# Decays of the scan moved to SBUF, one scan for a pair of states, and the freed PSUM banks given to the mixers and to the experts' output

## The chip, the core and the metric

One Trainium2 chip, one of its cores, one launch. The time is device microseconds (us) of that core. Five engines work side by side and each runs its own instructions strictly in order: PE (TensorE, matrix products), ACT (ScalarE, functions of one input), DVE (VectorE, elementwise work and scans), POOL (GpSimd, elementwise work and indirect DMAs) and SP, which here only starts DMAs. They wait for each other by semaphores. SBUF is the working memory of 128 partitions; PSUM is a smaller memory of eight banks, each one tile of 128 x 512 f32, into which PE writes. POOL touches no PSUM in this kernel.

## The reference, cut to what matters

Two layers work on 8 sequences of 512 tokens with 256 features. Layer 0 is a Mamba mixer, then a mixture of 16 experts (4 chosen for each token) and a shared expert. Layer 1 is a simpler state-space mixer ("SSM" below), then 8 experts (2 chosen). A layer norm stands behind each. The heart of the Mamba mixer is a recurrence over time, for each of 512 channels and 16 states:

```
dA = jnp.exp(d_t[..., None] * A)
h = h * dA + d_t[..., None] * B_t[:, None, :] * x_t[..., None]
y_t = jnp.sum(h * C_t[:, None, :], axis=-1)
```

The SSM mixer has the same recurrence for 256 channels and 16 states with a decay that doesn't depend on time.

## The kernel before, in words

**Mixers.** `MIXERS` gives the order of 8 Mamba mixers and 8 SSM mixers, one of each for a sequence. A sequence is laid out with channels on the partitions and the 512 time steps along a row. A Mamba mixer is cut into 32 *units*; a unit is one block of 128 channels and a pair of states, so two recurrences of 512 steps. An SSM mixer has 16 such units.

**One Mamba unit** passes four engines:

- POOL, `scan_input`, L748: the input of both recurrences, delta times x times B, 128 x 1024, into `ub`, a ring of four units in SBUF.
- ACT, `decays`, L838: the decays exp(delta * A) of one state each, 128 x 512, into the PSUM banks `da0` and `da1`. ACT writes a bank again once DVE is through with it (`bank_free`).
- DVE, `scan`, for each of the two states: L1059 scans `da` and `ub` into `da`, L1063 multiplies `da` by `c_rows` (C sent to all partitions) into `ub`. So each of the four instructions has one input in PSUM and one in SBUF.
- POOL, `add_pair`, L756, adds the two halves of the unit in `ub`; PE, L1304, sums four units into the bank `y_ps`; DVE takes that away at L1072 to L1078.

In the order of POOL, the input of unit k+1 stands just ahead of the addition of unit k-1, so between the ends of two units on DVE, POOL has one addition and one input to do. The input of a unit waits until PE has read the unit four before it (`reduced`).

**One SSM unit** has no multiplication and no addition: ACT copies the constant decay into a `da` bank (L842), DVE scans `da` and `ub` into `ub` (L1057), and PE sums both halves (L1312).

**Around the units.** Projections, transposes and small matrix products of the mixers all go through one PSUM bank, `mix`: PE fills it (`mix_filled`), DVE or ACT empties it (`mix_drained`), and only then PE fills it again. The convolution (L1009, L1014), SiLU (L1222) and softplus (L1228) of the next mixer stand between the units of the present one.

**Experts.** `SUBS` is a list of small pieces of expert work. For each, PE computes gate and up into one of three banks `gu_ps`, ACT takes the tanh (L858), DVE gates (L1026, L1033), PE transposes and multiplies into one bank `o_ps` (L1470, L1477), and ACT (L851) or DVE (L1043) copies that into `yo`, a ring of three tiles that is stored to DRAM. POOL scatters the tokens to the experts (L790) and gathers the results (L806) by indirect DMAs; DVE adds the gathered rows (L1204).

**Order.** `merged()` puts mixer pieces and expert pieces in one list, `ORDER`, by a table of costs and by what must be done first. Every engine walks that list, so the list is the order of each engine's instructions. `UNIT`, `MIX` and `BANK_O` number the units, the uses of `mix` and the uses of `o_ps`; those numbers are what the semaphores are compared with.

The PSUM banks before: `da` two, `y_ps` one, `mix` one, `o_ps` one, `gu_ps` three.

## Time and profile before

| | |
|---|---|
| median of three runs | 3686.34 us (3684.25 to 3689.5) |
| profiled execution: its time, its span | 3696.3 us, 3694.5 us |
| mean granted TensorE clock | 0.829 of full speed |
| PE busy | 2633.4 us, 71% |
| DVE busy | 2281.7 us, 62% |
| POOL busy | 1635.5 us, 44% |
| ACT busy | 1261.8 us, 34% |

The span is the profiled part of one execution; the execution's own time is 1.8 us longer. No engine is busy all the time: the work hands over from engine to engine. The eight Mamba mixers take up 2003 us of the span, by the stretches from their first to their last scan: 72 to 239, 250 to 534, 556 to 765, 776 to 1090, 1117 to 1335, 1506 to 1806, 1828 to 2045 and 2294 to 2588 us. The SSM mixers stand between and behind them, up to 3405 us, and expert work alone is left after that.

### The profile page before, as it was taken

How to read it: one execution, taken by the hardware profiler on the slowest of the kernel's cores; microseconds unless marked ns; L12 is line 12 of the kernel's file. 1: busy time of each engine (PE TensorE's matmuls, PEld its weight loads, DVE VectorE, ACT ScalarE, POOL GpSimd, SP SyncE). 2: the span in 40 equal slices, each digit the busy share in tenths (PEclk: the TensorE clock that was granted, in tenths of full speed). 3: DMA queues.
4: the chain of work that ended last, by engine and by line, in shares of the span. 5: the costliest groups of instructions: out<-in, count | busy, mean ns of one | idle time of the engine just before them, and what ended most of it. 6: DMA issues, size and time to landing. Idle time of an engine off the chain costs nothing.

```text
span 3694.5 us, 33044 instructions
## 1 busy us (share of the span) xinstructions
PE 2633.4 (71%) x8218; PEld 1428.9 (39%) x8218; DVE 2281.7 (62%) x3764; ACT 1261.8 (34%) x2468; POOL 1635.5 (44%) x1063
## 2 busy tenths in 40 slices
PE   3555675654677657877757688857778869797876
PEld 1124343322445424453424433533435333343544
DVE  4977558774557775686697645677555545545232
ACT  2242243241244332442433234334332434423222
POOL 2755346455345454453465542465443253433010
PEclk6567886866888878898878898879989879988898
DMA  8122552113556324685542354665645566666576
GB/s 281 52 75 82 182 174 69 64 51 125 182 175 196 111 66 149 202 263 171 181 136 98 129 181 141 222 200 187 224 164 177 176 193 212 209 225 228 185 266 221
DMA packets 318043, 611.99 MB, mean 166 GB/s; under 512 B 35360, under 2 KB 163488, under 8 KB 317728
## 3 DMA queue, kind: packets, MB, share of 16 engines
q1 hardware_dynamic: 299424, 559.53, 46.7%
q0 software_dynamic: 18432, 50.36, 4.1%
q8 instruction: 70, 1.15, 0.1%
q14 instruction: 117, 0.96, 0.1%
HBM read 509.08 MB, written 100.66 MB: 165 GB/s over the span
## 4 chain that ended last, share of the span: by engine, by line
PE 33%; DVE 21%; issue 15%; DMA 10%; POOL 9%; ACT 3%; SPq 2%; DVEq 0%; POOLq 0%; ACTq 0%
PE gu_ps L1457 8%; DVE da L1059 7%; PE o_ps L1477 4%; DMA gu_w<-gu_in 4%; POOL ub L748 4%; PE mix L1293 4%; PE y_ps L1312 4%; POOL xs_dram L790 3%; PE gu_ps L1450 3%; DVE ub L1063 2%; PE y_ps L1304 2%; DVE r L1204 2%; DMA ys_dram<-yo 2%; POOL gat L806 2%; PE gu_ps L1426 1%
## 5 line engine op out<-in xcount | busy, mean ns | idle before, releaser
L748 POOL TENSOR_TENSOR ub<-u_buf,b_rows 128x1024 f32<-128x1024 f32 x256 | 605.1, 2364 | 566.0 <-PE y_ps L1304 416.8
L1457 PE MATMUL gu_ps<-gu_w,tx 128*128 128x352 f32 (+1 forms) x1604 | 725.9, 579 | 48.9 <-DMA gu_w<-gu_in 48.1
L1059 DVE TENSOR_TENSOR_SCAN da<-da,ub 128x512 f32<-128x512 f32 x512 | 625.6, 1222 | 134.6 <-ACT da L838 92.4
L1304 PE MATMUL y_ps<-ub,par 128*128 128x512 f32 x512 | 365.0, 814 | 446.8 <-POOL ub L756 237.7
L838 ACT ACTIVATE da<-delta,par 128x512 f32<-128x512 f32 x512 | 345.5, 691 | 467.3 <-DVE ub L1063 466.8
L756 POOL TENSOR_TENSOR ub<-ub 128x512 f32<-128x512 f32 x256 | 326.7, 1276 | 347.3 <-DVE ub L1063 346.9
L1477 PE MATMUL o_ps<-dn_w,tx 88*128 88x256 f32 (+1 forms) x1604 | 440.4, 399 | 51.5 <-issue 49.5
L1026 DVE SCALAR_TENSOR_TENSOR tanh_f<-tanh_f,gu_ps 128x256 f32<-128x256 f32 (+1 forms) x497 | 188.4, 379 | 464.6 <-ACT tanh_f L858 463.5
L865 ACT COPY tx<-gu_ps 128x512 f32<-128x512 f32 (+1 forms) x426 | 218.4, 513 | 591.4 <-PE gu_ps L1434 380.1
L1477 PEld LDWEIGHTS o_ps<-dn_w,tx 88*128 88x128 f32 (+1 forms) x1604 | 317.3, 201 | 236.9 <-issue 183.1
L1457 PEld LDWEIGHTS gu_ps<-gu_w,tx 128*128 128x128 f32 x1604 | 304.1, 211 | 221.0 <-issue 125.0
L1057 DVE TENSOR_TENSOR_SCAN ub<-da,ub 128x512 f32<-128x512 f32 x256 | 297.6, 1205 | 113.8 <-ACT da L842 96.6
L1063 DVE TENSOR_TENSOR ub<-da,c_rows 128x512 f32<-128x512 f32 x512 | 353.6, 691 | 22.2 <-DMA c_rows<-bc_dram 4.7
L1304 PEld LDWEIGHTS y_ps<-ub,par 128*128 128x128 f32 x512 | 110.1, 243 | 608.5 <-POOL ub L756 203.7
L806 POOL DMA_INDIRECT gat<-ys_dram,slots x192 | 184.3, 960 | 324.3 <-DMA ys_dram<-yo 188.9
L1426 PE MATMUL gu_ps<-par,h 128*88 128x128 f32 (+1 forms) x802 | 171.6, 298 | 200.9 <-DVE h L1033 200.9
L858 ACT ACTIVATE tanh_f<-gu_ps 128x256 f32<-128x256 f32 (+1 forms) x497 | 178.1, 359 | 359.8 <-PE gu_ps L1450 222.1
L1312 PE MATMUL y_ps<-ub,par 128*16 128x512 f32 x512 | 266.4, 652 | 18.8 <-DVE ub L1057 18.8
L790 POOL DMA_INDIRECT xs_dram<-xg,slots x192 | 187.1, 975 | 209.1 <-DVE slots L1195 156.6
L1426 PEld LDWEIGHTS gu_ps<-par,h 128*88 128x88 f32 (+1 forms) x802 | 97.4, 140 | 404.8 <-issue 387.5
L851 ACT COPY yo<-o_ps 128x256 f32<-128x256 f32 x302 | 111.9, 371 | 398.0 <-PE o_ps L1477 256.4
L1450 PE MATMUL gu_ps<-xgT,gu_w 128*128 128x256 f32 x768 | 194.7, 404 | 49.2 <-DMA gu_w<-sgu_in 41.2
(137 smaller groups left out, 3133.4 us busy)
## 6 DMA issues: line engine op xcount, KB each, us to landing
dn_w<-dn_in SPq DMA_DIRECT2D x401, 256.0 KB, 3.5
gu_w<-gu_in SPq DMA_DIRECT2D x198, 512.0 KB, 5.1
gu_w<-gu_in SPq DMA_DIRECT2D x203, 352.0 KB, 4.3
xs<-xs_dram SPq DMA_DIRECT2D x302, 128.0 KB, 3.5
ys_dram<-yo SPq DMA_DIRECT2D x302, 128.0 KB, 3.3
b_rows<-bc_dram SPq DMA_DIRECT2D x64, 512.0 KB, 5.5
c_rows<-bc_dram SPq DMA_DIRECT2D x64, 512.0 KB, 5.8
gu_w<-sgu_in SPq DMA_DIRECT2D x48, 512.0 KB, 4.2
```

The costliest lines, as they stand in the source:

```text
L748: nc.gpsimd.tensor_tensor(ub[:, v % UNIT_RING], src.to_broadcast([P, 2, L]), rows[what][:, slot], ALU.mult).then_inc(bx_done, 1)
L756: nc.gpsimd.tensor_tensor(x[:, 0], x[:, 0], x[:, 1], ALU.add).then_inc(paired, 1)
L790: nc.gpsimd.indirect_dma_start(xs_dram[layer][g % 2], bass.IndirectOffsetOnAxis(ap=slots[layer][:, g, at:at + 1], axis=0), xg[:, MIXER_NO[ ...
L838: nc.scalar.activation(da[j][:], delta[:, c], ACT.Exp, scale=neg_a[:, c, s:s + 1]).then_inc(da_done, 1)
L1059: link(nc.vector.tensor_tensor_scan(da[j][:], da[j][:], x, 0.0, ALU.mult, ALU.add))
L1063: nc.vector.tensor_tensor(x, da[j][:], rows["c"][:, slot, j], ALU.mult).then_inc(bank_free, 1)
L1304: nc.tensor.matmul(y_ps[:], ident, ub[:, v % UNIT_RING, 0], start=(k % 4 == 0), stop=(k % 4 == 3)).then_inc(reduced, 1)
L1312: nc.tensor.matmul(y_ps[0:NST, :], onecol[:, NST - 1 - st:2 * NST - 1 - st], ub[:, v % UNIT_RING, j], start=(k == 0 and j == 0), stop=(k = ...
L1426: last = nc.tensor.transpose(bank[0:n, j * P:(j + 1) * P], h[:, no % H_RING, j * n:(j + 1) * n], ident)
L1450: last = nc.tensor.matmul(bank[:, which * D:(which + 1) * D], w[:, lo:lo + P], xgT[:, k, s.n * D:(s.n + 1) * D], start=(k == 0), stop=(k = ...
L1457: last = nc.tensor.matmul(bank[:, 0:n], tx[:, (first - 2) % TX_RING, 1, k], w[:, k * n:(k + 1) * n], start=(k == 0), stop=(k == KD - 1))
L1477: last = nc.tensor.matmul(o_ps[:, 0:D], tx[0:rows_n, (i - 1) % TX_RING, 0, j], w[0:rows_n, j * D:(j + 1) * D], start=(s.first and j == 0), ...
```

## The change

`ORDER` stays as it is. The decays of Mamba go into a tile `da` in SBUF that holds two units (a unit being both states in a row, 1024 values). Since one instruction now scans both states in a row, the decay at the first step of the second state is a zero, written once by POOL; ACT writes only the other 511 values of the second state. DVE does one scan of 1024 in place in `ub` and one multiplication of 1024 in place in `ub`. ACT may write a unit's decays when the unit two before it has been scanned (`scanned`). For the SSM, ACT's copies are gone: DVE reads the constant decay from the parameters in SBUF, repeated along the row. `unit_done` counts whole units, where `bank_free` counted states. The two PSUM banks that this frees are a second `mix` and a second `o_ps`, used in turn, each with its own semaphore; `gu_ps` keeps three. Where a wait on the single `mix` had also covered a tile that another piece reads, a wait of its own is added. The part of SBUF kept for POOL's DMA descriptors is set to 8192 bytes in a partition.

The core of the diff (the renamed waits in the pieces of the mixers are left out):

```diff
+MIX_BANKS, DA_RING = 2, 2
...
+def mamba_unit(b, k):
+
+    return MAMBA_NO[b] * UM + k
...
+        da = sb("da", [P, DA_RING, 2, L])
...
-        da = [ps(f"da{i}") for i in range(2)]
-        y_ps, mix, o_ps = ps("y_ps"), ps("mix"), ps("o_ps")
+        y_ps, o_ps = ps("y_ps"), [ps(f"o_ps{i}") for i in range(2)]
+        mix_ps = [ps(f"mix{i}") for i in range(MIX_BANKS)]
         gu_ps = [ps(f"gu_ps{i}") for i in range(BANKS)]
...
-        mix_filled, mix_drained = sem("mix_filled"), sem("mix_drained")
+        mix_filled = sem("mix_filled")
+        mix_drained = [sem(f"mix_drained{i}") for i in range(MIX_BANKS)]
...
-        down_done, o_drained = sem("down_done"), sem("o_drained")
+        down_done, o_drained = sem("down_done"), [sem(f"o_drained{i}") for i in range(2)]
...
+        def out_taken(i):
+
+            return o_drained[BANK_O[i] % 2], BANK_O[i] // 2 + 1
...
+        def mix_at(p):
+            return mix_ps[MIX[p] % MIX_BANKS]
+
+        def drained(p):
+
+            return mix_drained[MIX[p] % MIX_BANKS]
+
+        def uses(p):
+
+            return MIX[p] // MIX_BANKS + 1
...
+            nc.gpsimd.memset(da[:, :, 1, 0:1], 0.0)
...
-                pool.wait_ge(bank_free, units_scanned(v))
+                pool.wait_ge(unit_done, v + 1)
                 x = ub[:, v % UNIT_RING]
                 nc.gpsimd.tensor_tensor(x[:, 0], x[:, 0], x[:, 1], ALU.add).then_inc(paired, 1)
...
-            def decays(kind, b, k):
-                v = UNIT[kind, b, k]
-                if kind == "m":
-                    act.wait_ge(delta_done, 2 * MAMBA_NO[b] + 1 + (k // 4 == CB - 1))
+            def decays(b, k):
+                m = mamba_unit(b, k)
+                act.wait_ge(delta_done, 2 * MAMBA_NO[b] + 1 + (k // 4 == CB - 1))
+                act.wait_ge(scanned, max(m - DA_RING + 1, 0))
+                c = (k // 4) % 4
                 for j in range(2):
-                    n = state_bank(v, j)
-                    act.wait_ge(bank_free, max(n - 1, 0))
-                    if kind == "m":
-                        c, s = (k // 4) % 4, 8 * (k // 16) + 2 * (k % 4) + j
-                        nc.scalar.activation(da[j][:], delta[:, c], ACT.Exp,
-                                             scale=neg_a[:, c, s:s + 1]).then_inc(da_done, 1)
-                    else:
-                        c, s = k % 2, 2 * (k // 2) + j
-                        nc.scalar.copy(da[j][:], decay[:, c, s:s + 1].to_broadcast([P, L])).then_inc(da_done, 1)
+                    s = 8 * (k // 16) + 2 * (k % 4) + j
+                    nc.scalar.activation(da[:, m % DA_RING, j, j:], delta[:, c, j:], ACT.Exp,
+                                         scale=neg_a[:, c, s:s + 1]).then_inc(da_done, 1)
...
-                    nc.scalar.copy(yo[:, n % YO_RING], o_ps[:, 0:D]).then_inc(o_drained, 1)
+                    bank = BANK_O[i - 3] % 2
+                    nc.scalar.copy(yo[:, n % YO_RING], o_ps[bank][:, 0:D]).then_inc(o_drained[bank], 1)
...
-                    decays("m", p[1], p[2])
-                elif name == "su" and p[2] < US:
-                    decays("s", p[1], p[2])
+                    decays(p[1], p[2])
...
-            def scan(kind, b, k):
-                v = UNIT[kind, b, k]
+                    last.then_inc(o_drained[bank], 1)
+
+            def scan(b, k):
+                v, m = UNIT["m", b, k], mamba_unit(b, k)
+                x = ub[:, v % UNIT_RING]
+                dve.wait_ge(da_done, 2 * (m + 1))
+                dve.wait_ge(bx_done, v + 1)
+                nc.vector.tensor_tensor_scan(flat(x), flat(da[:, m % DA_RING]), flat(x), 0.0, ALU.mult,
+                                             ALU.add).then_inc(scanned, 1)
+                dve.wait_ge(scanned, m + 1)
+                half, slot = k // 16, k % 4
+                dve.wait_ge(rows_loaded["c", slot], 16 * ROWS_NO["rows", ("m", b), half, "c", slot])
+                nc.vector.tensor_tensor(x, x, rows["c"][:, slot], ALU.mult).then_inc(unit_done, 1)
+
+            def scan_ssm(b, k):
+                v = UNIT["s", b, k]
+                dve.wait_ge(bx_done, v + 1)
                 for j in range(2):
-                    n = state_bank(v, j)
-                    dve.wait_ge(da_done, n + 1)
-                    if j == 0:
-                        dve.wait_ge(bx_done, v + 1)
-                    x = ub[:, v % UNIT_RING, j]
-                    if kind == "s":
-                        nc.vector.tensor_tensor_scan(x, da[j][:], x, 0.0, ALU.mult, ALU.add).then_inc(bank_free, 1)
-                        continue
-                    link(nc.vector.tensor_tensor_scan(da[j][:], da[j][:], x, 0.0, ALU.mult, ALU.add))
-                    half, slot = k // 16, k % 4
-                    if j == 0:
-                        dve.wait_ge(rows_loaded["c", slot], 16 * ROWS_NO["rows", ("m", b), half, "c", slot])
-                    nc.vector.tensor_tensor(x, da[j][:], rows["c"][:, slot, j], ALU.mult).then_inc(bank_free, 1)
+                    x, s = ub[:, v % UNIT_RING, j], 2 * (k // 2) + j
+                    last = nc.vector.tensor_tensor_scan(x, decay[:, k % 2, s:s + 1].to_broadcast([P, L]), x, 0.0,
+                                                        ALU.mult, ALU.add)
+                last.then_inc(unit_done, 1)
...
-                pe.wait_ge(mix_drained, MIX[p])
-
-            def project(w, lo, src, blocks, rows_n=P):
+                pe.wait_ge(drained(p), MIX[p] // MIX_BANKS)
...
-                    pe.wait_ge(bank_free, units_scanned(v))
+                    pe.wait_ge(unit_done, v + 1)
...
+                    out = o_ps[out_no(i - 2) % 2]
                     if s.first:
-                        pe.wait_ge(o_drained, out_no(i - 2))
+                        pe.wait_ge(o_drained[out_no(i - 2) % 2], out_no(i - 2) // 2)
...
-    nc = bacc.Bacc("TRN2", target_bir_lowering=False, num_devices=1)
+    nc = bacc.Bacc("TRN2", target_bir_lowering=False, num_devices=1, dynamic_dma_scratch_size=8192)
```

What it does to the order of instructions, at three places. First DVE in the first Mamba mixer, from the end of one group of channels (`y<-y_ps,z_g`) to the next `z_g`, before; the words in brackets are the semaphores that the instruction waits for, and the scan prints under the name SCALAR_TENSOR_TENSOR:

```order
161 L1078 TENSOR_TENSOR y<-y_ps,z_g 128x512 [waits mix_drained,dve_step]
162 L1059 SCALAR_TENSOR_TENSOR da<-da,ub 128x512 [waits bx_done,da_done]
163 L1063 TENSOR_TENSOR ub<-da,c_rows 128x512 [waits c_loaded2,dve_step]
164 L1059 SCALAR_TENSOR_TENSOR da<-da,ub 128x512 [waits da_done]
165 L1063 TENSOR_TENSOR ub<-da,c_rows 128x512 [waits dve_step]
166 L1059 SCALAR_TENSOR_TENSOR da<-da,ub 128x512 [waits bx_done,da_done]
167 L1063 TENSOR_TENSOR ub<-da,c_rows 128x512 [waits c_loaded3,dve_step]
168 L1059 SCALAR_TENSOR_TENSOR da<-da,ub 128x512 [waits da_done]
169 L1063 TENSOR_TENSOR ub<-da,c_rows 128x512 [waits dve_step]
170 L1240 SCALAR_TENSOR_TENSOR z_g<-z_g,mix 128x512 [waits z_tanh]
```

The same place of DVE in the changed kernel:

```order
109 L1095 TENSOR_TENSOR y<-y_ps,z_g 128x512 [waits mix_drained0,dve_step]
110 L1066 SCALAR_TENSOR_TENSOR ub<-da,ub 128x1024 [waits bx_done,da_done]
111 L1071 TENSOR_TENSOR ub<-ub,c_rows 128x1024 [waits c_loaded2,scanned]
112 L1066 SCALAR_TENSOR_TENSOR ub<-da,ub 128x1024 [waits bx_done,da_done]
113 L1071 TENSOR_TENSOR ub<-ub,c_rows 128x1024 [waits c_loaded3,scanned]
114 L1262 SCALAR_TENSOR_TENSOR z_g<-z_g,mix 128x512 [waits z_tanh]
```

Four instructions of a unit became two of twice the length, all of whose inputs lie in SBUF. Then ACT at the passage from the fifth Mamba mixer to the first SSM mixer, before:

```order
738 L838 ACTIVATE da<-delta,par 128x512 [waits bank_free]
739 L915 ACTIVATE z_g<-mix 128x512 [waits y_drained,mix_filled]
740 L842 COPY da<-par 128x512 [waits bank_free] x4
741 L924 ACT_TABLE_LOAD [waits ln_done_mixer]
742 L924 ACTIVATE rstd<-mv,eps_b 128x4 [waits stat_done_mixer]
```

And in the changed kernel:

```order
740 L851 ACTIVATE da<-delta,par 128x511
741 L927 ACTIVATE z_g<-mix 128x512 [waits y_drained,mix_filled]
742 L934 ACT_TABLE_LOAD [waits ln_done_mixer]
743 L934 ACTIVATE rstd<-mv,eps_b 128x4 [waits stat_done_mixer]
```

The SSM copies with their waits are gone from ACT, and the second decay of a Mamba unit waits for nothing of its own. Last, PE at its start, where it fills `mix` for the first convolutions, before:

```order
1 L1293 MATMUL mix<-x_in,par 128x512 [waits mix_drained,x_loaded0,prep_dve,par_loaded]
2 L1293 MATMUL mix<-x_in,par 128x512
3 L1293 MATMUL mix<-x_in,par 128x512 [waits x_loaded0,mix_drained]
4 L1293 MATMUL mix<-x_in,par 128x512
5 L1293 MATMUL mix<-x_in,par 128x512 [waits x_loaded0,mix_drained]
```

And in the changed kernel:

```order
1 L1315 MATMUL mix<-x_in,par 128x512 [waits mix_drained0,x_loaded0,prep_dve,par_loaded]
2 L1315 MATMUL mix<-x_in,par 128x512
3 L1315 MATMUL mix<-x_in,par 128x512 [waits x_loaded0,mix_drained1]
4 L1315 MATMUL mix<-x_in,par 128x512
5 L1315 MATMUL mix<-x_in,par 128x512 [waits x_loaded0,mix_drained0]
```

Nothing moved here; the second filling no longer waits for the first to be emptied.

## Rows read from the trace of the kernel before

**Rows 1.** Page, the chain of work that ended last, shares by engine.
```profile
PE 33%; DVE 21%; issue 15%; DMA 10%; POOL 9%; ACT 3%; SPq 2%; DVEq 0%; POOLq 0%; ACTq 0%
```

**Rows 2.** Waits, whole span: who waited for whom, us in total, times, longest.
```profile
ACT da L838 <- DVE ub L1063: 466.8, 266, 11.2
DVE tanh_f L1026 <- ACT tanh_f L858: 463.5, 208, 12.7
...
DVE front_t L1009 <- PE mix L1293: 115.8, 28, 14.9
...
DVE ub L1057 <- ACT da L842: 96.6, 36, 9.4
DVE da L1059 <- ACT da L838: 92.4, 36, 7.9
```

**Rows 3.** Windows of the eight Mamba mixers: stretch, length, each engine's busy us.
```profile
72.00:239.00 167.00, 88.84 (x106) 26.91 (x107) 142.25 (x161) 56.76 (x82) 114.27 (x65) 0.59 0.18 64
...
sum 2003.00, PE 1310.70 PEld 748.63 DVE 1460.14 ACT 689.22 POOL 1040.03; mean PE 163.84 PEld 93.58 DVE 182.52 ACT 86.15 POOL 130.00
```

**Rows 4.** Lines by form: count, busy us, mean ns, idle before and its releasers.
```profile
L1059 DVE TENSOR_TENSOR_SCAN da<-da,ub 128x512 f32<-128x512 f32 x512 | 625.6, 1222 | 134.6 <-ACT da L838 92.4 <-POOL ub L748 41.7
L748 POOL TENSOR_TENSOR ub<-u_buf,b_rows 128x1024 f32<-128x1024 f32 x256 | 605.1, 2364 | 566.0 <-PE y_ps L1304 416.8 <-DMA b_rows<-bc_dram 147.9
...
L1063 DVE TENSOR_TENSOR ub<-da,c_rows 128x512 f32<-128x512 f32 x512 | 353.6, 691 | 22.2 <-DMA c_rows<-bc_dram 4.7
...
L756 POOL TENSOR_TENSOR ub<-ub 128x512 f32<-128x512 f32 x256 | 326.7, 1276 | 347.3 <-DVE ub L1063 346.9
...
L1057 DVE TENSOR_TENSOR_SCAN ub<-da,ub 128x512 f32<-128x512 f32 x256 | 297.6, 1205 | 113.8 <-ACT da L842 96.6 <-POOL ub L748 16.3
```

**Rows 5.** Timeline of DVE, 66 to 76 us: start, duration, line, operation, tiles.
```profile
70.04 1.90 DVE L1228 SCALAR_TENSOR_TENSOR delta<-delta,front_t 128x512 f32<-128x512 f32 x1 [6.00 <-ACT front_t L906]
72.04 1.23 DVE L1059 TENSOR_TENSOR_SCAN da<-da,ub 128x512 f32<-128x512 f32 x1
...
75.78 1.22 DVE L1059 TENSOR_TENSOR_SCAN da<-da,ub 128x512 f32<-128x512 f32 x1
```

**Rows 6.** Timeline of POOL, 66 to 80 us.
```profile
69.05 2.34 POOL L748 TENSOR_TENSOR ub<-u_buf,b_rows 128x1024 f32<-128x1024 f32 x1 [3.66 <-DMA b_rows<-bc_dram]
72.75 2.34 POOL L748 TENSOR_TENSOR ub<-u_buf,b_rows 128x1024 f32<-128x1024 f32 x1 [1.36 <-DMA b_rows<-bc_dram]
```

**Rows 7.** Timeline of DVE, 1426 to 1446 us.
```profile
1426.22 0.68 DVE L1222 SCALAR_TENSOR_TENSOR xc<-front_t 128x512 f32<-128x512 f32 x1
...
1436.54 7.58 DVE L1222 SCALAR_TENSOR_TENSOR xc<-front_t 128x512 f32<-128x512 f32 x1
```

**Rows 8.** Timeline of POOL, 1426 to 1446 us.
```profile
1426.31 1.43 POOL L790 DMA_INDIRECT xs_dram<-xg,slots  x1 [0.30 <-issue]
...
1436.63 2.35 POOL L748 TENSOR_TENSOR ub<-xp,c_rows 128x1024 f32<-128x1024 f32 x1
...
1441.22 2.34 POOL L748 TENSOR_TENSOR ub<-xp,c_rows 128x1024 f32<-128x1024 f32 x1
```

**Rows 9.** Lines by form: one operation of DVE at two widths.
```profile
L1026 DVE SCALAR_TENSOR_TENSOR tanh_f<-tanh_f,gu_ps 128x256 f32<-128x256 f32 x294 | 121.8, 414 | 344.0 <-ACT tanh_f L858 343.4
...
L1026 DVE SCALAR_TENSOR_TENSOR tanh_f<-tanh_f,gu_ps 128x176 f32<-128x176 f32 x203 | 66.6, 328 | 120.7 <-ACT tanh_f L858 120.1
```

**Rows 10.** Timeline of POOL, 366 to 380 us, two inputs an addition apart.
```profile
372.31 2.35 POOL L748 TENSOR_TENSOR ub<-u_buf,b_rows 128x1024 f32<-128x1024 f32 x1
...
375.83 2.33 POOL L748 TENSOR_TENSOR ub<-u_buf,b_rows 128x1024 f32<-128x1024 f32 x1
```

**Rows 11.** Timeline of POOL, 1336 to 1352 us, where an SSM mixer begins.
```profile
1338.62 2.34 POOL L748 TENSOR_TENSOR ub<-xp,b_rows 128x1024 f32<-128x1024 f32 x1
...
1345.53 2.34 POOL L748 TENSOR_TENSOR ub<-x2T,b_rows 128x1024 f32<-128x1024 f32 x1
```

**Rows 12.** Timeline of DVE, 1336 to 1352 us, the first scan of that mixer.
```profile
1341.22 2.33 DVE L1057 TENSOR_TENSOR_SCAN ub<-da,ub 128x512 f32<-128x512 f32 x2
```

More of the change, by code:

```diff
@@ L869, in piece @@
                 name = p[0]
+                mix = mix_at(p) if p in MIX else None
                 if name == "f":
@@ L1003, in _, with convolve @@
             dve.wait_ge(prep_dve, 3)
-            def convolve(b, m):
+            def convolve(p):
+                b, m = p[1:]
+                mix = mix_at(p)
                 dve.wait_ge(mix_filled, MIX["in", b, m] + 1)
@@ L1038, in experts @@
                     dve.wait_ge(weighted, RT_NO[0, b] + 1)
+                    bank = BANK_O[i - 3] % 2
                     for t in range(2):
@@ L1109, in route @@
                 if i == 0:
+                    p = ("rt", layer, b, 0)
+                    mix = mix_at(p)
                     width = e if layer else e + 1
@@ L1159, in dispatch @@
                 if i == 0:
+                    p = ("dsp", layer, g, 0)
+                    mix = mix_at(p)
                     dve.wait_ge(mix_filled, MIX["dsp", layer, g, 0] + 1)
@@ L1211, in piece @@
                 name = p[0]
+                mix = mix_at(p) if p in MIX else None
                 if name == "f":
@@ L1216, in piece @@
                     if m < CB:
[L1217 removed]
+                        convolve(p)
                     if m >= 1:
@@ L1323, in piece @@
                 name = p[0]
+                mix = mix_at(p) if p in MIX else None
                 if name == "f":
@@ L1330, in piece @@
                     pe.wait_ge(x_loaded[no % 2], 16 * (no // 2 + 1))
-                    project(w_in, m * P, [x_in[:, no % 2, k] for k in range(KD)], KD).then_inc(mix_filled, 1)
+                    project(mix, w_in, m * P, [x_in[:, no % 2, k] for k in range(KD)], KD).then_inc(mix_filled, 1)
                 elif name == "xpj":
@@ L1335, in piece @@
                     pe.wait_ge(silu_done, MAMBA_NO[b] * CB + CB)
-                    project(w_x, 0, [xc[:, k] for k in range(CB)], CB, XD).then_inc(mix_filled, 1)
+                    project(mix, w_x, 0, [xc[:, k] for k in range(CB)], CB, XD).then_inc(mix_filled, 1)
                 elif name == "dt":
@@ L1348, in piece @@
                     fill(p)
-                    project(w_in, DI + c * P, [x_in[:, MAMBA_NO[b] % 2, k] for k in range(KD)], KD).then_inc(mix_filled, 1)
+                    project(mix, w_in, DI + c * P, [x_in[:, MAMBA_NO[b] % 2, k] for k in range(KD)], KD).then_inc(mix_filled, 1)
                 elif name == "out":
@@ L1392, in piece @@
                     if m == 0:
-                        pe.wait_ge(mix_drained, MIX["ctr", b, KD - 1] + 1)
-                    project(w_pin, m * P, [x2T[:, b % 2, k] for k in range(KD)], KD).then_inc(mix_filled, 1)
+                        pe.wait_ge(drained(("ctr", b, KD - 1)), uses(("ctr", b, KD - 1)))
+                    project(mix, w_pin, m * P, [x2T[:, b % 2, k] for k in range(KD)], KD).then_inc(mix_filled, 1)
                 elif name == "sdl":
@@ L1469, in experts @@
                         for t in range(2):
-                            last = nc.tensor.matmul(o_ps[:, t * D:(t + 1) * D], h[:, no % H_RING, t * P:(t + 1) * P],
+                            last = nc.tensor.matmul(out[:, t * D:(t + 1) * D], h[:, no % H_RING, t * P:(t + 1) * P],
                                                     w[:, (s.q % 2) * D:(s.q % 2 + 1) * D],
@@ L1476, in experts @@
                         for j in range(2):
-                            last = nc.tensor.matmul(o_ps[:, 0:D], tx[0:rows_n, (i - 1) % TX_RING, 0, j],
+                            last = nc.tensor.matmul(out[:, 0:D], tx[0:rows_n, (i - 1) % TX_RING, 0, j],
                                                     w[0:rows_n, j * D:(j + 1) * D], start=(s.first and j == 0),
```

86 lines of the change are left out of this document (42 added, 44 removed).

## The prediction, made before the changed kernel had run

> **What bounds the kernel now.** I read the chain of waits first. No engine holds it: PE has a third, DVE a fifth, the rest is spread [rows 1]. So the kernel is bounded by hand-overs, and a change is worth what it does to them. The list of waits says which they are [rows 2]. ACT stood 466.8 us before its decays until DVE had emptied a bank, and ACT runs in order, so the experts' tanh stands behind that; DVE stood 463.5 us for those tanhs, 92.4 and 96.6 us for decays, and 115.8 us for PE to fill `mix` again for the convolution. Third, the windows [rows 3]: in the eight Mamba mixers DVE is busy 1460 of 2003 us and POOL 1040. These two carry the units, and together they are busy for longer than the stretches last (2500 against 2003 us). They can do so only because they work at the same time. The rest of this text turns on whether they still can.
>
> **What the timelines show of two SBUF inputs.** Softplus, L1228, reads two SBUF tiles. At 70.04 us it began while POOL's L748 ran from 69.05 to 71.39, and it ended at 71.94 [rows 5, 6]: 1.90 us, where 512 columns take DVE 0.69 in L1063 [rows 4]. Taken from the end of POOL's instruction it is 0.55. The scan right behind it (one input in PSUM) began at 72.04, took its usual 1.23, and POOL's next L748 ran across its end unhindered. L1222, two SBUF inputs again, takes 0.68 beside POOL's indirect DMAs, but 7.58 us at 1436.54: POOL then ran three L748, from 1436.63 to 1443.56, and the instruction ended 0.56 behind the third [rows 7, 8]. I went through all 32 L1222 and 16 L1228: each that overlaps elementwise work of POOL for more than a moment is longer, and none of L1059, L1063 or L1057 is. So an instruction of DVE with both inputs in SBUF and an elementwise one of POOL exclude each other, and today the scans escape since `da` is in PSUM.
>
> The Trainium skill, page "SBUF — State Buffer", section "SBUF: two separate sides", has this as a port pair that DVE (with two SBUF inputs, or in a two-port mode) and GpSimd share as an exclusive lock: who starts first has it for the whole instruction. By that rule alone the longest wait would be one POOL instruction, and the term for mixer starts below would be nothing (3823 us). The row with 7.58 us disagrees on that point, and I go by the row.
>
> **The change, part by part.**
>
> *Instructions of a unit.* From the first scan of one unit to that of the next with nothing between is 3.74 us (72.04 to 75.78) [rows 5], of four instructions of 1222 and 691 ns twice [rows 4]. Doubling a width doesn't double the time: L1026 takes 414 ns at 256 columns and 328 at 176 [rows 9], so 1.075 ns a column and 139 ns fixed. One scan of 1024 is then 2 x 1222 - 139 = 2305 ns (2444 if nothing is saved), one multiplication 2 x 691 - 139 = 1243 ns (1382). Sum some 3.52 us with hand-overs: 0.22 less on each of 256 units, **-56 us**; ends 0 and -70.
>
> *Exclusion in Mamba.* Now both DVE instructions of a unit have two SBUF inputs and both of POOL's are elementwise on SBUF. POOL's pair, one addition and one input, takes 3.52 us (372.31 to 375.83) [rows 10], so a unit takes at least 3.52 + 3.52 = 7.04 us; the first mixer now runs at 5.2 us a unit (167 us for 32) [rows 3]. The addition of unit k can only start when unit k is multiplied, and it and the next input must be through before the next scan: POOL's 3.52 us have to fit in the gap between two units. A gap longer than that (DVE does other work or waits) hides them; a shorter one grows to it. From DVE's timeline I read the 31 gaps of each mixer. 141 of the 248 are under 3.5 us (25, 14, 22, 13, 22, 10, 21, 14 by mixer) and sum to 136 us; the other 107 sum to 896. Growth: 141 x 3.5 - 136 = **+358 us**. The ends: 0, if the lock doesn't bind the scan; 894 us (8 x 31 x 3.6) if no gap hid anything, which the long gaps exclude.
>
> *Exclusion in SSM.* The decay read from SBUF makes L1057 such an instruction too. POOL has one input of 2.35 a unit. About 23 of the 120 gaps between units are shorter; they grow by **+35 us** (ends 0 and 128 x 2.35 = 301).
>
> *Starts of mixers.* POOL writes several units ahead without a break, in an SSM mixer four from 1338.62 to 1347.87 [rows 11]; the first scan now comes at 1341.22 in the middle of it [rows 12] and would come behind it, 6.7 us later. Some starts are hidden by the end of the mixer before, so I take 3 of those 6.7 for 16 mixers: **+50 us** (0 to 107).
>
> *What is saved in waits.* ACT has two units of room and no copies in SSM, so the 92.4 and 96.6 us for decays go; of the 115.8 for the convolution the second `mix` bank gives back about half, 58. Sum 247 [rows 2]. Part of it lies in gaps that POOL fills anyway, a fifth by the lengths of the gaps: **-200 us**. The 463.5 us for the tanh I leave as they are: ACT itself stands for gate and up of PE when its decays don't hold it. If half of them went too the saving would be 430. Ends 0 and -430. What is late next behind the removed waits is the lock.
>
> *At nothing:* the second `o_ps` (DVE and PE hardly stand before it), POOL's one memset, the 511-wide decay, and the added waits of PE for tiles (what they name was also covered by the single bank; behind them on PE stand the units' sums). These cost a fraction of a us each if they came out uncovered.
>
> Sum: -56 + 358 + 35 + 50 - 200 = +187 us on the profiled execution's 3696.3, 3883 us. That one lies 10 us above the median, so 3686.3 + 187 = **3873 us**.
>
> **Rivals.**
>
> *No exclusion for scans (faster).* The lock might concern only the operations seen above, not a scan or an in-place multiplication. Then nothing grows: -56 - 200 = -256, 3430 us. It decides from the point where an L1066 runs beside an L748 at 2.3 us. For it: no row shows a scan with two SBUF inputs. Against: the cause in the rows is where the inputs lie, and two different lines of DVE show it.
>
> *The gains reach further and cancel it.* With ACT free, the tanhs come early and long gaps shrink: the full -430 would give 3686 - 56 + 443 - 430 = 3643; I put this case at 3650 to 3770, centre 3720. For it: DVE idles 543 of the 2003 us in Mamba. Against: a gap can't shrink below 3.5 us any more, and DVE held by the lock delays the gates on which PE waits.
>
> *The lock and none of the gains.* What ACT and PE give back is taken by waits of the same gaps: -56 + 358 + 35 + 50 = +387, and some 50 more where gates and additions behind a held scan make PE late: 4123 us, case 3980 to 4200. For it: gap and wait are the same time counted twice in part.
>
> **Chances.** Forecast (3770 to 3980) 0.54, no exclusion 0.10, cancelled 0.17, no gains 0.19. The range 3680 to 4100 leaves out the first rival and the outer parts of the others, about 0.2. A difference under 0.2% (7 us) can't be told from none here. Faster: 0.10 and 0.05 of the cancelled case, 0.15; same 0.02; slower 0.83.
>
> **What the profile after would show.** L1066 and L1071 at means well over 2.3 and 1.24 us, in steps that end just behind an L748 or L756 of POOL; if they have those durations, the exclusion is wrong. The eight Mamba stretches at 7 us a unit or more, the first grown from 167 to about 235 us, those with long gaps least. ACT's wait before its decays mostly gone, DVE's wait for them at nearly nothing. SSM stretches nearly unchanged. If the first mixer grows and the total doesn't, the savings were too small in my sum; if SSM stretches grow like Mamba's, the starts and the lock there were.

## The result: 7% slower, and the profile after

| | before | changed |
|---|---|---|
| median of four runs each, on one chip | 3685.3 us | 3945.25 us (3938.8 to 3950.15) |
| ratio, 95% interval | | 1.0707 (1.0682 to 1.0731) |
| profiled execution's span | 3694.5 us | 3940.8 us |
| mean granted TensorE clock | 0.829 | 0.809 |

The change costs 260 us; 187 were forecast. The page of the changed kernel, its busy times and then the shares of the chain of waits by engine:

```profile
PE 2625.3 (67%) x8218; PEld 1445.3 (37%) x8218; DVE 2709.2 (69%) x3252; ACT 1118.7 (28%) x2212; POOL 2041.1 (52%) x1064
...
PE 25%; DVE 24%; issue 21%; POOL 13%; DMA 9%; ACT 3%; SPq 1%; DVEq 0%; POOLq 0%; ACTq 0%
```

DVE issues 512 instructions fewer and is booked as busy for 428 us more; POOL does the same work and is booked for 406 us more. The chain [rows 1] moved from PE (33 to 25%) to POOL (9 to 13%), DVE (21 to 24%) and "issue" (15 to 21%). The granted clock is a little lower too, but PE's busy time didn't grow with it (2625 us, 2633 before). Where the time is, the lines of the changed kernel say (columns as in [rows 4]):

```profile
L761 POOL TENSOR_TENSOR ub<-u_buf,b_rows 128x1024 f32<-128x1024 f32 x256 | 764.7, 2988 | 476.6 <-PE y_ps L1326 319.8 <-DMA b_rows<-bc_dram 155.5
L1066 DVE TENSOR_TENSOR_SCAN ub<-da,ub 128x1024 f32<-128x1024 f32 x256 | 754.3, 2946 | 143.8 <-ACT da L851 84.7 <-POOL ub L761 58.9
L1071 DVE TENSOR_TENSOR ub<-ub,c_rows 128x1024 f32<-128x1024 f32 x256 | 535.8, 2093 | 9.7 <-DMA c_rows<-bc_dram 0.9
L769 POOL TENSOR_TENSOR ub<-ub 128x512 f32<-128x512 f32 x256 | 468.9, 1831 | 379.0 <-DVE ub L1071 379.0
...
L1078 DVE TENSOR_TENSOR_SCAN ub<-par,ub 128x512 f32<-128x512 f32 x256 | 390.8, 1571 | 34.2 <-POOL ub L761 34.2
```

L761, L1066, L1071, L769 and L1078 are the input, the scan, the multiplication, the addition and the SSM scan. The shortest L1066 takes 2.26 us and the shortest L1071 1.22; their means are 2.95 and 2.09. POOL's pair went from 2.36 and 1.28 us [rows 4] to 2.99 and 1.83. All four are longer than their own work, by 0.5 to 0.9 us. How that comes about stands in the timeline. DVE of the changed kernel in its first mixer, 72 to 101 us (start, duration):

```profile
84.10 3.35 DVE L1066 TENSOR_TENSOR_SCAN ub<-da,ub 128x1024 f32<-128x1024 f32 x1
87.48 3.19 DVE L1071 TENSOR_TENSOR ub<-ub,c_rows 128x1024 f32<-128x1024 f32 x1
90.60 3.34 DVE L1066 TENSOR_TENSOR_SCAN ub<-da,ub 128x1024 f32<-128x1024 f32 x1
93.97 3.19 DVE L1071 TENSOR_TENSOR ub<-ub,c_rows 128x1024 f32<-128x1024 f32 x1
```

and POOL of the same kernel in the same window:

```profile
85.26 4.33 POOL L761 TENSOR_TENSOR ub<-u_buf,b_rows 128x1024 f32<-128x1024 f32 x1
89.55 2.24 POOL L769 TENSOR_TENSOR ub<-ub 128x512 f32<-128x512 f32 x1
91.75 4.32 POOL L761 TENSOR_TENSOR ub<-u_buf,b_rows 128x1024 f32<-128x1024 f32 x1
```

Follow the ends: scan 87.45, input 89.59, multiplication 90.67, addition 91.79, scan 93.94, input 96.07. They take turns. Each is recorded from a start that lies before the other engine's end, and ends about its own length behind that end: from one end to the next pass 2.14, 1.08, 1.12 and 2.15 us. A unit takes 6.50 us (84.10 to 90.60), where it took 3.74 with nothing between [rows 5]; the mean of this mixer went from 5.2 to 6.75 us a unit.

The windows of the eight Mamba mixers, as in [rows 3] but at their new places:

```profile
72.00:288.00 216.00, 83.03 (x106) 25.37 (x106) 207.40 (x98) 55.21 (x82) 190.67 (x65) 0.58 0.14 49
...
sum 2262.00, PE 1339.64 PEld 770.92 DVE 1813.38 ACT 675.57 POOL 1394.34; mean PE 167.46 PEld 96.36 DVE 226.67 ACT 84.45 POOL 174.29
```

2003 us became 2262: 259 us, more than the span grew by (246). All that lies outside these stretches became 13 us shorter. The window of the eighth mixer before (2294 to 2588 us) lies somewhat too early: its first scan starts at 2307 us and its last product ends at 2595. From the first scan to the last product the stretches grew by 49, 32, 29, 32, 42, 12, 42 and 23 us, 261 in all: least in the sixth, where 21 of the 31 gaps of DVE between units were longer than 3.5 us, and most in the first, where 6 were.

Last the waits of the changed kernel, to be held against [rows 2]:

```profile
DVE tanh_f L1038 <- ACT tanh_f L869: 436.2, 190, 12.4
...
PE y_ps L1326 <- POOL ub L769: 382.2, 84, 40.3
...
ACT da L851 <- DVE ub L1066: 307.9, 69, 14.1
...
DVE ub L1066 <- ACT da L851: 84.7, 52, 9.2
...
DVE front_t L1021 <- PE mix L1315: 73.2, 10, 14.5
```

ACT's wait before its decays fell from 466.8 to 307.9 us and DVE's for the convolution from 115.8 to 73.2. DVE's wait for Mamba decays, which I expected to vanish, is 84.7 us after 92.4. The bank had never been what made them late. The longest of these waits in the kernel before, 190 to 201 us, first the timeline of ACT and then that of DVE:

```profile
197.83 0.58 ACT L888 COPY front_t<-mix 48x512 f32<-48x512 f32 x1 [9.17 <-PE mix L1293]
198.31 1.30 ACT L838 ACTIVATE da<-delta,par 128x512 f32<-128x512 f32 x2
...
199.03 1.23 DVE L1059 TENSOR_TENSOR_SCAN da<-da,ub 128x512 f32<-128x512 f32 x1 [7.87 <-ACT da L838]
```

ACT stood 9.17 us for PE to fill `mix`, and the decays, behind that copy in ACT's order, came late by it. Of the 92 us, the last thing that ACT had itself waited for was the decay bank in 0.7; in most of the rest it was PE, for `mix` or for the experts. In the changed kernel PE accounts for 61 of the 84.7 us in the same way, and the room for decays for hardly any.

### The profile page after: what moved, and what is told of

It is laid out like the page before. It is cut to its first block, busy times and chain, and to the rows that moved or that the text cites. A ratio compares the mean times of both kernels' runs of the same rounds, so it can differ in the third digit from the quotient of the medians.

```text
span 3940.8 us, 32223 instructions
## 1 busy us (share of the span) xinstructions
PE 2625.3 (67%) x8218; PEld 1445.3 (37%) x8218; DVE 2709.2 (69%) x3252; ACT 1118.7 (28%) x2212; POOL 2041.1 (52%) x1064
## 4 chain that ended last, share of the span: by engine, by line
PE 25%; DVE 24%; issue 21%; POOL 13%; DMA 9%; ACT 3%; SPq 1%; DVEq 0%; POOLq 0%; ACTq 0%
DVE ub L1066 10%; PE gu_ps L1485 7%; POOL ub L761 5%; PE o_ps L1506 4%; POOL xs_dram L803 4%; DMA gu_w<-gu_in 3%; POOL ub L769 2%; PE mix L1315 2%; PE gu_ps L1478 2%; PE y_ps L1334 2%; DVE r L1225 2%; POOL gat L819 2%; PE y_ps L1326 2%; DVE ub L1078 2%; DVE ub L1071 2%
## 5 line engine op out<-in xcount | busy, mean ns | idle before, releaser
L761 POOL TENSOR_TENSOR ub<-u_buf,b_rows 128x1024 f32<-128x1024 f32 x256 | 764.7, 2988 | 476.6 <-PE y_ps L1326 319.8
L1066 DVE TENSOR_TENSOR_SCAN ub<-da,ub 128x1024 f32<-128x1024 f32 x256 | 754.3, 2946 | 143.8 <-ACT da L851 84.7
L1485 PE MATMUL gu_ps<-gu_w,tx 128*128 128x352 f32 (+1 forms) x1604 | 747.3, 594 | 58.8 <-DMA gu_w<-gu_in 57.9
L769 POOL TENSOR_TENSOR ub<-ub 128x512 f32<-128x512 f32 x256 | 468.9, 1831 | 379.0 <-DVE ub L1071 379.0
L1071 DVE TENSOR_TENSOR ub<-ub,c_rows 128x1024 f32<-128x1024 f32 x256 | 535.8, 2093 | 9.7 <-DMA c_rows<-bc_dram 0.9
L851 ACT ACTIVATE da<-delta,par 128x512 f32<-128x512 f32 (+1 forms) x512 | 338.4, 715 | 308.0 <-DVE ub L1066 307.9
L1078 DVE TENSOR_TENSOR_SCAN ub<-par,ub 128x512 f32<-128x512 f32 x256 | 390.8, 1571 | 34.2 <-POOL ub L761 34.2
L819 POOL DMA_INDIRECT gat<-ys_dram,slots x192 | 213.3, 1111 | 306.9 <-DMA ys_dram<-yo 187.5
L803 POOL DMA_INDIRECT xs_dram<-xg,slots x192 | 215.0, 1120 | 208.8 <-DVE slots L1216 156.6
L1225 DVE SCALAR_TENSOR_TENSOR r<-gat,wts,r 128x256 f32<-128x256 f32 x192 | 148.3, 774 | 173.2 <-DMA gat<-ys_dram,slots 123.5
```

Of the source, the lines that this page charges most:

```text
L761: nc.gpsimd.tensor_tensor(ub[:, v % UNIT_RING], src.to_broadcast([P, 2, L]), rows[what][:, slot], ALU.mult).then_inc(bx_done, 1)
L769: nc.gpsimd.tensor_tensor(x[:, 0], x[:, 0], x[:, 1], ALU.add).then_inc(paired, 1)
L803: nc.gpsimd.indirect_dma_start(xs_dram[layer][g % 2], bass.IndirectOffsetOnAxis(ap=slots[layer][:, g, at:at + 1], axis=0), xg[:, MIXER_NO[ ...
L819: nc.gpsimd.indirect_dma_start(gat[:, n % 2, k, :], None, ys_dram[layer][g], bass.IndirectOffsetOnAxis(ap=slots[layer][:, g, at:at + 1], a ...
L851: nc.scalar.activation(da[:, m % DA_RING, j, j:], delta[:, c, j:], ACT.Exp, scale=neg_a[:, c, s:s + 1]).then_inc(da_done, 1)
L1066: nc.vector.tensor_tensor_scan(flat(x), flat(da[:, m % DA_RING]), flat(x), 0.0, ALU.mult, ALU.add).then_inc(scanned, 1)
```

## The experiments

The theory on trial: a DVE instruction with two SBUF inputs and a POOL instruction that reads SBUF exclude each other, and the place of the decays alone makes that so. The main rival: the place costs nothing, and the loss is in handing units over whole and in place. The times in us below are the ratio to the kernel before, measured on the same chip, less one, times 3686.

**The place alone.** The kernel before, with this edit (and the smaller part for DMA descriptors):

```diff
-        da = [ps(f"da{i}") for i in range(2)]
+        da = [sb(f"da{i}", [P, L]) for i in range(2)]
```

> The kernel before with one thing changed: the two decay tiles lie in SBUF instead of PSUM (and the part of SBUF for DMA descriptors is 8192 bytes). Four DVE instructions of 512 a unit as before, one mix bank, one o_ps bank, ACT's room unchanged. Theory (an instruction of DVE with two SBUF inputs and an elementwise one of POOL exclude each other): all 768 scans and 512 multiplications are now of that kind, nothing is saved; by the sum of the prediction +358 +35 +50, so 4130 us (4030 to 4200), slower than the full change. Rival (the place costs nothing; what made the change slow is that a unit is handed over only as a whole and in place): within 10 us of 3685.

Measured: 4145.35 us, ratio 1.1235 (1.1191 to 1.1278), +455 us. Same instructions, same waits, same banks as the kernel before; its lines:

```profile
L1059 DVE TENSOR_TENSOR_SCAN da<-da,ub 128x512 f32<-128x512 f32 x512 | 862.7, 1685 | 120.3 <-ACT da L838 83.4 <-POOL ub L748 36.5
L748 POOL TENSOR_TENSOR ub<-u_buf,b_rows 128x1024 f32<-128x1024 f32 x256 | 689.6, 2694 | 550.3 <-PE y_ps L1304 405.0 <-DMA b_rows<-bc_dram 144.0
...
L1063 DVE TENSOR_TENSOR ub<-da,c_rows 128x512 f32<-128x512 f32 x512 | 581.9, 1136 | 19.7 <-DMA c_rows<-bc_dram 2.1
```

The scan went from 1222 to 1685 ns and the multiplication from 691 to 1136. The rival, which wanted 3685 us, is out. What the change does beyond the move saves 195 of these 455 us. In the profiled execution the eight Mamba stretches grew by 389 us and the rest of the span by 60.

The edit also makes the part for DMA descriptors smaller, which was not run by itself. The trace speaks against a price of it: 274 of POOL's 384 indirect DMA instructions overlap none of DVE's scans and products, and these take 965 ns in the mean, as in the kernel before (966). The other 110 take 1361. PE is busy for 90 us more in this execution, at a granted clock of 0.794 where it was 0.829; what part of the 455 us comes through that slower PE isn't separated.

**SSM decays from SBUF, and from PSUM.** Two kernels on the base of the kernel before, Mamba untouched. In both ACT's 256 copies are gone. In the first the scan reads the parameter in SBUF, in the second a few columns of a PSUM bank, which ACT writes once a mixer:

```diff
-                        nc.vector.tensor_tensor_scan(x, da[j][:], x, 0.0, ALU.mult, ALU.add).then_inc(bank_free, 1)
+                        nc.vector.tensor_tensor_scan(x, decay[:, k % 2, st:st + 1].to_broadcast([P, L]), x, 0.0,
+                                                     ALU.mult, ALU.add).then_inc(bank_free, 1)
...
+                        nc.vector.tensor_tensor_scan(x, da[0][:, at:at + 1].to_broadcast([P, L]), x, 0.0,
+                                                     ALU.mult, ALU.add).then_inc(bank_free, 1)
```

> The kernel before with the SSM part of the change alone: no copies of ACT, DVE scans with the constant decay repeated from SBUF; Mamba untouched. Theory (exclusion): the 256 copies of ACT and DVE's 97 us of waits for them go, the scans pay some 35 to 60 us to POOL: 3640 us (3600 to 3690), and scans of a mean over 1205 ns with POOL's instruction ending just before they do. Rival (no exclusion): 3590 us or less and scans of 1.2 us throughout.

> As the run with SSM decays from SBUF, but ACT copies the 32 constant decays once a mixer into the first columns of a decay bank, and DVE repeats them along the row from PSUM. Same instructions of DVE, one input in PSUM. Theory (exclusion): keeps the saving without the price, so 30 to 60 us below the run from SBUF, 3590 us (3560 to 3630), scans at 1.2 us. Rival (no exclusion): the same time as the run from SBUF within 5 us.

Measured: from SBUF 3728.54 us, ratio 1.0093 (1.0057 to 1.0129), +34 us; from PSUM 3684.81 us, ratio 0.9979 (0.9959 to 0.9998), -8 us. The scans, from SBUF:

```profile
L1057 DVE TENSOR_TENSOR_SCAN ub<-par,ub 128x512 f32<-128x512 f32 x256 | 386.9, 1556 | 36.0 <-POOL ub L748 36.0
```

and in the kernel with them in PSUM, with three of its waits:

```profile
L1062 DVE TENSOR_TENSOR_SCAN ub<-da,ub 128x512 f32<-128x512 f32 x256 | 296.7, 1203 | 34.8 <-POOL ub L748 29.9 <-ACT da L920 4.9
...
DVE tanh_f L1027 <- ACT tanh_f L858: 468.5, 211, 12.3
...
ACT yo L851 <- PE o_ps L1483: 298.2, 162, 4.7
...
DVE front_t L1260 <- ACT front_t L969: 60.8, 8, 12.0
```

The same instruction takes 1556 ns with both inputs in SBUF and 1203 with one in PSUM, and 42 us lie between the kernels: that is what the SSM part pays. But what it saves is 8 us, not 50 to 100: both expectations missed their times, though 42 us lie in the 30 to 60 expected between the two. DVE's wait for the copies fell from 96.6 us to 4.9. DVE's wait for the tanhs hardly moved (463.5 to 468.5 us); what came back stands at other places, on DVE at L1260 (60.8 us, 25.7 before) and before POOL's inputs (29.9, 16.3 before), on ACT before PE's expert work (298.2 us for the copies of the output, 256.4 before). So DVE's waits for the copies were mostly not what held the work up.

**One mix bank.** The changed kernel with `MIX_BANKS` at 1:

```diff
-MIX_BANKS, DA_RING = 2, 2
+MIX_BANKS, DA_RING = 1, 2
```

> The changed kernel with one mix bank instead of two. My sum gave the second bank half of 115.8 us, 58: 4000 us (3965 to 4010). Rival (DVE's wait for the convolution lies in gaps that POOL fills anyway): 3945 us within 10.

Measured: 4048.74 us, ratio 1.0967 (1.0931 to 1.1003), +356: the second bank is worth 96 us, and I had taken 58 and then discounted it. Both expectations missed. Waits of this kernel:

```profile
ACT z_g L927 <- PE mix L1315: 213.7, 32, 12.0
...
DVE front_t L1021 <- PE mix L1315: 103.8, 20, 14.1
...
PE mix L1315 <- DVE z_g L1262: 32.5, 14, 8.2
...
PE mix L1315 <- DVE front_t L1026: 22.3, 8, 3.5
```

The last two lines show PE standing before `mix`. PE runs in order, so expert work stands behind it; with two banks these are 0 and 4.0 us. Only DVE's side of it was in my sum. Between the two profiled executions DVE's wait for the convolution falls by 31 us (103.8 to 73.2) and these two of PE by 51, and of the 111 us between those executions 45 lie in the Mamba stretches and 66 outside. That PE's waits carry what DVE's don't is read from the profile, not tried by itself.

**Without POOL's reads.** The same work left out of the kernel before and of the changed one, which then compute other values and serve for their times alone:

```diff
-                nc.gpsimd.tensor_tensor(ub[:, v % UNIT_RING], src.to_broadcast([P, 2, L]), rows[what][:, slot],
-                                        ALU.mult).then_inc(bx_done, 1)
+                nc.gpsimd.memset(ub[:, v % UNIT_RING], 0.0).then_inc(bx_done, 1)
...
-                nc.gpsimd.tensor_tensor(x[:, 0], x[:, 0], x[:, 1], ALU.add).then_inc(paired, 1)
+                nc.gpsimd.tensor_tensor(x[:, 0, 0:8], x[:, 0, 0:8], x[:, 1, 0:8], ALU.add).then_inc(paired, 1)
```

> Left out: POOL's multiplication for the input of a unit (a memset of zeros of the same 128 x 1024 stands there, which reads nothing) and all but 8 of 512 columns of its addition, in the kernel before. It is the yardstick for the same edit in the changed kernel. 3600 us (3450 to 3690): POOL was rarely what others waited for.

> The same work left out of the changed kernel. Theory (exclusion with POOL's reading instructions makes the loss): with it gone the changed kernel is the faster one, by what its second mix bank (104 us in the run with one) and shorter unit (56 us) save: 100 to 250 us under the same edit of the kernel before; scans at 2.26 us, multiplications at 1.23. Rival (whole units handed over in place cost the time): it stays slower than that yardstick by 100 us or more.

Measured: 3541.31 us (ratio 0.9586, 0.9542 to 0.963) on the base of before and 3414.69 us (0.9265, 0.9231 to 0.93) on the base of the changed kernel. The sign turned: the changed kernel is now 127 us faster than its yardstick by the medians (118 by the ratios), where it was 260 slower. Lines of the changed one with this edit:

```profile
L1065 DVE TENSOR_TENSOR_SCAN ub<-da,ub 128x1024 f32<-128x1024 f32 x256 | 585.7, 2288 | 152.3 <-ACT da L850 109.5 <-POOL ub L761 42.5
...
L761 POOL MEMSET ub<- 128x1024 f32 x384 | 364.7, 955 | 1275.0 <-PE y_ps L1333 543.0 <-PE y_ps L1325 479.8 <-DMA b_rows<-bc_dram 193.0
L1070 DVE TENSOR_TENSOR ub<-ub,c_rows 128x1024 f32<-128x1024 f32 x256 | 319.8, 1249 | 9.7 <-DMA c_rows<-bc_dram 1.0
...
L768 POOL TENSOR_TENSOR ub<-ub 128x8 f32<-128x8 f32 x256 | 154.3, 603 | 569.2 <-DVE ub L1070 569.1
```

and the short addition in the kernel before with this edit:

```profile
L755 POOL TENSOR_TENSOR ub<-ub 128x8 f32<-128x8 f32 x256 | 53.8, 210 | 694.8 <-DVE ub L1062 694.8
```

The scan is at 2288 ns and the multiplication at 1249, beside 384 memsets of POOL. The addition of 8 columns, which still reads, takes 603 ns in the mean there and 210 in the kernel whose DVE has an input in PSUM: POOL waits for DVE as DVE for POOL. The edit also takes work off POOL (a memset is 955 ns where the input was 2364), so the 127 us aren't the price without exclusion of the full kernel; they show its sign and the state of the two DVE lines.

**The scan's result in PSUM.** The changed kernel with one `mix` and one `o_ps` bank, the freed two as target of the scan. The scan's inputs stay in SBUF:

```diff
-                nc.vector.tensor_tensor_scan(flat(x), flat(da[:, m % DA_RING]), flat(x), 0.0, ALU.mult,
+                dve.wait_ge(unit_done, v)
+                nc.vector.tensor_tensor_scan(flat(h_ps[:]), flat(da[:, m % DA_RING]), flat(x), 0.0, ALU.mult,
...
-                nc.vector.tensor_tensor(x, x, rows["c"][:, slot], ALU.mult).then_inc(unit_done, 1)
+                nc.vector.tensor_tensor(x, h_ps[:], rows["c"][:, slot], ALU.mult).then_inc(unit_done, 1)
```

> The changed kernel with one mix and one o_ps bank, and with the two freed banks as target of the Mamba scan: both inputs of the scan still lie in SBUF, the multiplication has one in PSUM again. To be held against the changed kernel with one mix bank, 4049 us. Theory (exclusion by inputs): only the multiplication is freed, at 1.24 us throughout, its 222 us above that go in part: 3900 us (3830 to 3970). Rival (the place of the output or being in place matters): the scan too returns to 2.3 us and the time to under 3800.

Measured: 3914.78 us, ratio 1.0628 (1.0587 to 1.0669), +231 us, against +356 with one mix bank. Its lines:

```profile
L1068 DVE TENSOR_TENSOR_SCAN h_ps<-da,ub 128x1024 f32<-128x1024 f32 x256 | 763.8, 2984 | 205.0 <-ACT da L852 131.9 <-POOL ub L762 68.1
...
L1073 DVE TENSOR_TENSOR ub<-h_ps,c_rows 128x1024 f32<-128x1024 f32 x256 | 313.4, 1224 | 10.8 <-DMA c_rows<-bc_dram 2.1
```

It is the inputs that decide: the scan stays at 2984 ns (2946 in the changed kernel) although it writes to PSUM, and the multiplication is at its own 1224 though it writes to SBUF; none of the 256 is longer than 1225. This kernel beats the changed one with one output bank fewer and one mix bank fewer.

**One output bank.** The changed kernel with one `o_ps` (the bank numbers taken modulo 1 in place of 2).

> The changed kernel with one bank for the experts' output instead of two. Predicted at nothing: 3945 us within 10. Rival: ACT's copies stand 143 us for stores, and PE behind them can now not go on, so 20 to 60 us slower.

Measured: 3943.27 us, ratio 1.0709 (1.0665 to 1.0754): nothing that can be told from none, as costed; the intervals leave room for some 19 us either way. The second bank could have gone to something else.

**Room for one unit of decays.** `DA_RING` at 1 in place of 2.

> The changed kernel with room for one unit of decays instead of two: ACT writes them only when the unit before has been scanned. Theory that the room carries the rest of the saving (88 us between the run with the place alone and the run with one mix bank): 4000 to 4040 us. Rival (the shorter unit carries it, since POOL holds DVE long enough for ACT's 1.4 us): within 15 us of 3945.

Measured: 3974.68 us, ratio 1.0769 (1.072 to 1.0817), +283: the second unit's room is worth 23 us; from end to end of the two intervals it could be -4 to 50. Neither expectation has it; it lies between them. ACT's wait before its decays doubled and DVE's for them hardly moved:

```profile
ACT da L851 <- DVE ub L1066: 634.5, 142, 14.8
...
DVE ub L1066 <- ACT da L851: 87.2, 66, 8.9
```

**PE adds the halves.** Three bases, one edit: POOL's addition is gone and PE multiplies both halves of a unit by the identity into `y_ps`:

```diff
-                    nc.tensor.matmul(y_ps[:], ident, ub[:, v % UNIT_RING, 0], start=(k % 4 == 0),
-                                     stop=(k % 4 == 3)).then_inc(reduced, 1)
+                    nc.tensor.matmul(y_ps[:], ident, ub[:, v % UNIT_RING, 0], start=(k % 4 == 0), stop=False)
+                    nc.tensor.matmul(y_ps[:], ident, ub[:, v % UNIT_RING, 1], start=False,
+                                     stop=(k % 4 == 3)).then_inc(reduced, 1)
```

> A try for a faster kernel without exclusion: the kernel before, SSM decays in a PSUM bank, and POOL's addition of the two halves left to PE, which sums eight halves into its bank instead of four sums. POOL's instruction of 1.27 us and one hand-over of each Mamba unit go, PE has 256 matrix products of 128 x 512 more (two records of 0.81 us each, some 400 us busy). By the waits of PE for the addition (237.7 us) against that work in PE's idle time: 3660 us (3600 to 3740). Rival (PE is the bound of the Mamba stretches): 3750 us or more.

> The changed kernel with the same edit, so of POOL's two elementwise instructions a unit only the input is left, 2.35 us. Theory (exclusion): a unit needs 3.5 + 2.35 = 5.9 us of the pair instead of 7.04; of what scans and multiplications spend over their own length (about 400 us) more than a third goes: 3800 us (3720 to 3880). Rival (the extra PE work eats it): 3945 or more.

> The kernel whose Mamba scan writes to PSUM (3915 us), with the same edit: only the scan and POOL's input exclude each other, 2.3 + 2.35 us a unit, which is less than the 5.2 us of the fastest mixer before. Theory (exclusion): little of it is left, 3740 us (3680 to 3830). Rival: as for the other, 3915 or more.

Measured: on the kernel before with SSM decays in PSUM 3682.43 us (ratio 0.9982, 0.9964 to 1.0), against 0.9979 without the edit: nothing. On the changed kernel 3869.42 us (1.0506, 1.0478 to 1.0533), 74 us less. On the kernel that scans into PSUM 3852.16 us (1.0451, 1.0423 to 1.0479), 65 us less. Both gains fall short of what I expected (145 and 175); the first time still lies in its range, the second doesn't. On the changed kernel:

```profile
L761 POOL TENSOR_TENSOR ub<-u_buf,b_rows 128x1024 f32<-128x1024 f32 x256 | 756.7, 2966 | 1115.0 <-PE y_ps L1324 887.5 <-DMA b_rows<-bc_dram 226.9
L1063 DVE TENSOR_TENSOR_SCAN ub<-da,ub 128x1024 f32<-128x1024 f32 x256 | 709.5, 2772 | 162.8 <-ACT da L848 111.3 <-POOL ub L761 50.7
L1068 DVE TENSOR_TENSOR ub<-ub,c_rows 128x1024 f32<-128x1024 f32 x256 | 489.9, 1914 | 11.8 <-DMA c_rows<-bc_dram 3.0
```

With one POOL instruction of a unit gone, scan and multiplication still cost 2772 and 1914 ns: the two lines are booked for 91 us less together, of some 400 that they spend over their own length. 71 scans and 90 products of 256 are more than 0.1 us over their shortest, where 129 and 150 were. How much of the missing gain PE's added products took wasn't tried apart.

No kernel here that does all the work beats the one before clearly. SSM decays in a PSUM bank come to 0.9979, with an interval that just ends below one.

## Why the prediction was right, step by step, and where it missed

What bounds it, and the exclusion: right. The kernel lost its time in the Mamba stretches, DVE and POOL take turns, and the place alone does it (+455 us; the sum had 443 for the three terms of exclusion). Split: the SSM part measured 42 us between its two kernels, where I had 35 for gaps and up to half of the 50 for starts; the remaining 413 are Mamba's and the starts', where I had 358 and the rest of the 50.

That 443 comes so near to 455 is in part luck, as two parts of the Mamba term missed in opposite ways. The unit under full exclusion was mis-sized, 6.50 us and not 7.04: the four instructions' own lengths add up to 7.1, but each ends 0.11 to 0.21 us less than its own length behind the end of the one before. And gaps over 3.5 us were to hide everything. With the place alone, the 141 units ahead of the shorter gaps take 284 us more, not 358, and the 107 ahead of the longer ones 99 us more, not 0.

One reading of the kernel before was wrong. I had written that each L1222 or L1228 that overlaps POOL's elementwise work for more than a moment is longer. Five L1222 overlap an L748 by 0.37 us and keep their length; it is POOL's instruction that is longer there (0.23 us above its 2.35). First DVE, then POOL:

```profile
983.43 0.68 DVE L1222 SCALAR_TENSOR_TENSOR xc<-front_t 128x512 f32<-128x512 f32 x1
...
983.75 2.58 POOL L748 TENSOR_TENSOR ub<-u_buf,b_rows 128x1024 f32<-128x1024 f32 x1 [3.74 <-PE y_ps L1304]
```

That is exclusion too, with DVE ahead. The rule of the Trainium skill, page "SBUF — State Buffer", section "SBUF: two separate sides", that who starts first has the pair for the whole instruction and the other fully blocks, agrees with this pair and with the turns in the timeline (ends 87.45, 89.59, 90.67, 91.79), better than I gave it credit for. At the start of the first SSM mixer the two scans together take 6.36 us, one POOL instruction ahead of each. The eight first SSM units spend 21 us over their own length in all and the eight first Mamba scans 4, so of my 50 us for the starts about half shows there; what it cost in time isn't separated further. But one instruction isn't always the longest wait. Of the 768 scans and products of the changed kernel with two SBUF inputs, 334 last beyond the end of one of POOL's elementwise instructions that ran beside them, and 6 beyond that of two to four. The longest scan, at 434.78 us, takes 9.07 us, more than any one instruction of POOL beside its own 2.26: four of POOL's, at their usual lengths, went by up to 441.70. Why it is sometimes several stays open.

The unit's own instructions: -56 in the sum. The runs leave 68 for it: from the place alone (+455) to the changed kernel with one mix bank (+356) are 99 us, of which 8 are the SSM copies, 23 the room and 0 the output bank. That remainder holds the merged hand-over as well and isn't shown for the width alone. The lengths themselves came out at 2.26 and 1.22 us for 2.31 and 1.24.

The savings in waits are the step that failed. I had -200. The runs give 96 (second mix bank) + 8 (copies) + 23 (room) = 127. The 96.6 us that DVE stood for the copies went and were worth 8. The 92.4 us for Mamba decays, which the room for two units was to end, didn't go (84.7): they hang on what ACT waits for ahead of the decays, mostly PE, and the bank made up 0.7 of them. What the room gives (23 us) doesn't come from that row, which is 87.2 us with room for one unit. The second mix bank was worth 96 and not 58, since I read only DVE's wait and not PE's own before the bank, behind which the experts stand.

Together: 413 + 42 - 68 - 127 = 260. This closes by construction, as 413 and 68 are remainders, and it joins differences taken on the kernel before with others taken on the changed one. The sum was short by 73 us, as much as the savings were too high; the exclusion, 12 too low, and the unit, 12 too small a gain, cancel.

At nothing: right for the second `o_ps` (3943 against 3945 us). The others weren't tried singly.

The signs in the profile: durations and turns as said; the first mixer grew to 216 us, not 235, and its units to 6.75 us, not 7, by the shorter turn; SSM stretches as said. The units of the other mixers are at 7 us or more, as said. Wrong: ACT's wait before its decays stayed at 307.9 us and DVE's for them at 84.7, both said to go.

The rivals: no exclusion for scans is out by every run that gave them two SBUF inputs beside POOL's reads; the gains didn't cancel it (127 us of waits and not 430); the lock with none of the gains (4123) is what the place alone comes near (4145).

## What to carry to other kernels

Before an operand of DVE is moved from PSUM to SBUF, look at what POOL runs beside it: a PSUM input, even one, kept 1280 instructions free of POOL here, and was worth more (455 us) than everything that the two freed banks and a merged instruction gave back (195). Find in the trace the one operation that already has the new kind of inputs and read its ends against the other engine's. And a wait in the list names who came last, not why: before counting on it, follow the releaser back to what it waited for itself. 96.6 us of waits for copies were worth 8; 92.4 us for decays weren't due to the bank at all; while a second mix bank was worth 96, where DVE's row for it fell by 31 and PE's two by 51.
